# Attention projection spread over four units, FFN second product by tile over nine units from weights kept on chip

## The chip, the cores and the metric
One core of one Trainium2 chip. The metric is the device time of one execution in microseconds (us). Before the change: median of three runs 1482.06 us, lowest 1480.99, highest 1482.55. The engines named here: TensorE (PE in the profile, its weight loads PEld), VectorE (DVE), ScalarE (ACT), GpSimd (POOL), and SyncE (SP), which only issues DMAs.

## What is computed
Two gated layers on x of 8 x 256 rows of 512, here taken as 2048 rows, 16 tiles of 128. Layer 0 is a WKV recurrence and a ternary-weight FFN (`_L0_*`). Layer 1, in which nearly all of the change lies, is quantized cross-attention with 16 heads of 32 over 2048 keys and a ternary-weight gated FFN of width 1408:

```python
    # _L1_xattn_ref(x, cond, Wq, bq, Wkv, bkv, Wp, bp); here _layernorm(x) and ctx_2048
    q = (x @ Wq + bq).reshape(1, B * N, H, hd)
    kv = (cond @ Wkv + bkv).reshape(1, -1, 2, H, hd)
    ...
    q = _fq_sym(q, axis=-1); k = _fq_sym(k, axis=-1); v = _fq_sym(v, axis=2)
    attn = jax.nn.softmax(jnp.einsum('bhqd,bhkd->bhqk', q, k), axis=-1)
    attn = _fq_unsigned(attn, axis=-1)
    out = jnp.einsum('bhqk,bhkd->bhqd', attn, v)
    return out @ Wp + bp

    # _L1_ffn_ref(x, w1, w2, w3); _bitlinear(x, w) = x @ ternary(w).T
    hidden = jax.nn.sigmoid(_bitlinear(x, w1)) * _bitlinear(x, w2)
    return _bitlinear(hidden, w3)

    # each layer: x = x + tanh(g_xattn[i]) * xattn(layernorm(x)); x = x + tanh(g_ffn[i]) * ffn(layernorm(x))
```

## The kernel before
The program has four stages, each a block in which every engine runs its own instruction list, and engines meet through semaphores. `load_inputs`, `mixer_keys_and_values` and `bit_ffn_and_queries` (its tiles carry the prefix `fq_`) fill the first 500 us. They end with keys and values in SBUF and queries, up weights and down weights as scratch in HBM. The last stage, `attention_and_ffn` (prefix `at_`), takes the other two thirds of the time.

**Units and slots.** A unit is one tile of 128 query rows with one head: 16 x 16 = 256 units. Every engine walks the same list of slots; in slot s it does its share of unit s, or of an earlier unit by a fixed lag, and whatever else is due there by the constants at lines 1185 to 1210. For a unit: TensorE makes the scores, 128 x 2048, in two halves (L1412); VectorE evicts each half with a scale and keeps the row minimum (L1532); GpSimd makes the bias (L1617); ScalarE the exponential to uint8 (L1717); two slots later VectorE transposes it (L1541) into one of two buffers, SyncE writes that to HBM (L1362) and reads it back turned (L1369); four slots later GpSimd casts it to fp16 (L1626); six slots later TensorE weighs the values with it (L1425). TensorE can be at most one unit ahead of the evictions, since there are two score buffers: `scores` waits for `scaled` of the same half of the unit before.

**Per tile** (16 units): the outputs are scaled (L1635), turned (`turn_outputs`, L1437), projected and added. `project` makes five products into `pM`: the bias, as a row of fp32 under a matrix of ones (L1447), then the four parts of the contraction (L1448). In slots 26 and 27 of the tile each half takes one part. `gain` (L1644) adds the result to the rows in slot 29, VectorE takes the statistics in slot 33.

**Per group of two tiles** (32 units, the period of which the prediction speaks; a unit's place in it is s modulo 32): rows are normalized (`normalize_rows`, L1675), turned (`turn_rows`, L1459) and split into two fp16 parts. `up` (L1479) makes the two up products, eleven steps of two slots, from slot 56, into two PSUM banks `pG`; VectorE makes the hidden product (L1561), ScalarE and GpSimd its high and low fp16 parts (L1762, L1667). `down` (L1492) is the second product: for each of eleven weight pieces both tiles, two fp16 parts each, in seven slots from 81. Its first product waits for the low parts of all eleven pieces. `finish` (L1577) adds it to the rows, both tiles in slot 88.

**Weights on their way.** Up pieces (256 KB) and down pieces (128 KB) pass through eight places of 512 values in the free part of `X`, issued by SyncE in the same list as everything else, up pieces six slots ahead and down pieces four. Each load waits for the last user of its place:

```python
                position = up_position(grp, j)
                if position >= PLACES:
                    sp.wait_ge(*used(position - PLACES + 1))
```

SyncE issues one after the other, so what stands behind such a wait stands too. The slot order of each engine is written out by the `for s in range(SLOTS)` loops.

## Time and profile before
| | before |
|---|---|
| median of 3 runs | 1482.06 us |
| profiled execution | 1478.97 us |
| its span | 1477.2 us |
| granted TensorE clock, mean | 0.886 of full |
| busy: TensorE, VectorE, ScalarE, GpSimd | 1156.4, 1233.1, 993.8, 834.0 us |
| DMA | 272.65 MB, mean 185 GB/s |

The busy tenths of the page show the stages. Each digit is one fortieth of the span, some 37 us, and 9 means 90% or more:

```profile
PE   2788884699997188788788778778878888887886
PEld 1344442355553023234444444444444443553554
DVE  5899996678885299999989998998999998999711
ACT  3869975879994167766766765775766776676622
POOL 5445541111110267777876876776777777777731
PEclk9899996799999556668989999988998997999999
DMA  7655736514557355555656656656666756657633
```

The last stage begins at the fourteenth slice. In it VectorE is near full in every slice, TensorE and GpSimd at 60 to 80%, and the last two slices, after the last unit, are thin on all engines but TensorE. Of the costliest groups, these four carry the stage; the last two fields are busy time with the mean of one in ns, and idle time ahead with what ended most of it:

```profile
L1717 ACT ACTIVATE at_E<-at_SS,at_nbias 128x2048 uint8<-128x2048 f32 x256 | 512.6, 2002 | 274.1 <-POOL at_nbias L1617 273.8
L1532 DVE TENSOR_SCALAR_CACHE_REDUCE at_SS<-at_pS,NQS 128x1024 f32<-128x1024 f32 x512 | 634.7, 1267 | 48.4 <-PE at_pS L1412 47.9
L1626 POOL CAST at_ET<-at_EP 128x2048 f16<-128x2048 uint8 x256 | 483.7, 1890 | 39.6 <-DMA at_EP<-e_scratch 30.9
L1412 PE MATMUL at_pS<-KT,at_QT 128*128 128x512 bf16 x1024 | 357.8, 436 | 84.5 <-DVE at_SS L1532 56.5
```

### The profile page before, as it was taken

To read this page: it belongs to the slowest core of one execution; us is meant where nothing else is said; L and a number is where in the kernel's file an instruction comes from. 1 tells how busy PE (TensorE), PEld (TensorE's weight loads), DVE (VectorE), ACT (ScalarE), POOL (GpSimd) and SP (SyncE) were. 2 spreads that over 40 slices of the span, in tenths; PEclk is the share of its full clock that TensorE was granted. 3 is DMA by queue.
4 is the path that set the end of the run, shared out by engine and by line. 5 is a ranking of instruction groups with operands and counts; after the bars stand their busy time and mean duration, and the time that the engine had idled before them with its cause. 6 is when DMAs were issued, how large, how long until landed. Compare 5 with 4: busy or idle time off the path is not lost.

```text
span 1477.2 us, 26013 instructions
## 1 busy us (share of the span) xinstructions
PE 1156.4 (78%) x8944; PEld 627.0 (42%) x8944; DVE 1233.1 (83%) x2172; ACT 993.8 (67%) x1249; POOL 834.0 (56%) x868
## 2 busy tenths in 40 slices
PE   2788884699997188788788778778878888887886
PEld 1344442355553023234444444444444443553554
DVE  5899996678885299999989998998999998999711
ACT  3869975879994167766766765775766776676622
POOL 5445541111110267777876876776777777777731
PEclk9899996799999556668989999988998997999999
DMA  7655736514557355555656656656666756657633
GB/s 284 235 171 171 217 91 222 185 52 141 143 161 261 112 179 184 167 179 187 216 184 207 206 184 206 199 184 202 208 189 204 226 179 209 212 183 225 216 99 103
DMA packets 288741, 272.65 MB, mean 185 GB/s; under 512 B 59745, under 2 KB 226657, under 8 KB 285794
## 3 DMA queue, kind: packets, MB, share of 16 engines
q1 hardware_dynamic: 276642, 266.67, 56.9%
q10 hardware_dynamic: 11968, 4.33, 1.1%
q8 instruction: 71, 1.16, 0.3%
q14 instruction: 60, 0.49, 0.1%
HBM read 174.33 MB, written 96.60 MB: 183 GB/s over the span
## 4 chain that ended last, share of the span: by engine, by line
POOL 20%; issue 15%; PE 14%; DVE 12%; DMA 3%; ACT 1%; SPq 0%; POOLq 0%; DVEq 0%; ACTq 0%
POOL at_ET L1626 15%; DVE at_SS L1532 8%; PE at_pM L1448 3%; DVE at_EW L1541 3%; PE at_pS L1412 3%; PE at_pG L1479 3%; PE at_pG L1492 2%; POOL at_nbias L1617 2%; DMA at_EP<-e_scratch 2%; PE at_pO L1425 1%; POOL at_HT L1667 1%; PE at_pM L1447 1%; DMA e_scratch<-at_EW 1%; POOL at_ON L1635 1%; POOL at_OT L1675 0%
## 5 line engine op out<-in xcount | busy, mean ns | idle before, releaser
L1717 ACT ACTIVATE at_E<-at_SS,at_nbias 128x2048 uint8<-128x2048 f32 x256 | 512.6, 2002 | 274.1 <-POOL at_nbias L1617 273.8
L1532 DVE TENSOR_SCALAR_CACHE_REDUCE at_SS<-at_pS,NQS 128x1024 f32<-128x1024 f32 x512 | 634.7, 1267 | 48.4 <-PE at_pS L1412 47.9
L1626 POOL CAST at_ET<-at_EP 128x2048 f16<-128x2048 uint8 x256 | 483.7, 1890 | 39.6 <-DMA at_EP<-e_scratch 30.9
L1412 PE MATMUL at_pS<-KT,at_QT 128*128 128x512 bf16 x1024 | 357.8, 436 | 84.5 <-DVE at_SS L1532 56.5
L1425 PEld LDWEIGHTS at_pO<-VI,at_ET 128*128 128x128 f16 x4096 | 168.7, 99 | 226.7 <-POOL at_ET L1626 172.2
L1425 PE MATMUL at_pO<-VI,at_ET 128*128 128x32 f16 x4096 | 183.4, 180 | 102.1 <-POOL at_ET L1626 82.4
L1479 PE MATMUL at_pG<-X 128*128 128x256 f16 x1408 | 205.1, 275 | 16.0 <-DVE VM L1561 13.4
L1541 DVE STREAM_TRANSPOSE at_EW<-at_E 128x512 uint32<-128x512 uint32 x256 | 181.0, 707 | 17.5 <-DMA e_scratch<-at_EW 8.8
L1479 PEld LDWEIGHTS at_pG<-X 128*128 128x128 f16 x1408 | 134.6, 98 | 105.8 <-issue 38.6
L1617 POOL TENSOR_SCALAR at_nbias<-at_low 128x1 f32<-128x1 f32 x256 | 73.5, 287 | 181.6 <-DVE at_SS L1532 171.8
L1412 PEld LDWEIGHTS at_pS<-KT,at_QT 128*128 128x128 bf16 x1024 | 72.3, 101 | 162.8 <-DVE at_SS L1532 87.4
L1492 PE MATMUL at_pG<-X,at_HT 128*128 128x512 f16 x352 | 102.5, 416 | 5.4 <-POOL at_HT L1667 4.4
L1041 POOL TENSOR_SCALAR fq_moments<-fq_moments 128x1 f32<-128x1 f32 x16 | 3.6, 224 | 167.3 <-DVE fq_moments L1139 167.3
L1667 POOL TENSOR_TENSOR at_HT<-VM,at_HT 128x256 f16<-128x256 f32 x88 | 59.1, 672 | 42.9 <-ACT at_HT L1762 38.9
L364 POOL TENSOR_TENSOR KT<-KT,mx_C 128x512 f32<-128x512 f32 x32 | 46.9, 1487 | 61.7 <-ACT KT L427 61.7
L527 PE MATMUL mx_pV<-mx_wkv,mx_CV 128*128 128x512 f32 x128 | 69.7, 695 | 0.0
L1448 PE MATMUL at_pM<-at_wp,at_OT 128*128 128x512 f32 x128 | 69.1, 622 | 0.0
L1151 DVE TENSOR_REDUCE fq_small<-KT 128x1 f32<-128x2048 f32 x16 | 36.6, 2286 | 36.1 <-ACT KT L965 36.1
L823 PE MATMUL fq_pH<-KT,fq_XT 128*128 128x512 f16 x256 | 61.6, 393 | 6.5 <-ACT KT L965 5.4
L1561 DVE SCALAR_TENSOR_TENSOR VM<-VM,at_pG 128x256 f32<-128x256 f32 x88 | 34.4, 391 | 34.9 <-ACT VM L1756 34.9
L586 DVE TENSOR_TENSOR_SCAN KT<-mx_decays,KT 128x255 f32<-128x255 f32 x64 | 57.0, 930 | 6.0 <-POOL KT L364 6.0
L843 PE MATMUL fq_pO<-KT 128*128 128x512 f16 x256 | 60.1, 389 | 0.0
(210 smaller groups left out, 1691.1 us busy)
## 6 DMA issues: line engine op xcount, KB each, us to landing
e_scratch<-at_EW SPq DMA_DIRECT2D x256, 256.0 KB, 2.1
at_EP<-e_scratch SPq DMA_DIRECT2D x256, 256.0 KB, 3.1
X<-up_scratch SPq DMA_DIRECT2D x88, 256.0 KB, 3.3
fq_raw<-in_w SPq DMA_DIRECT2D x24, 704.0 KB, 5.6
VI<-in_w SPq DMA_DIRECT2D x16, 1024.0 KB, 6.5
X<-down_scratch SPq DMA_DIRECT2D x88, 128.0 KB, 2.9
kt_scratch<-mx_KTS SPq DMA_DIRECT2D x16, 512.0 KB, 4.9
KT<-kt_scratch SPq DMA_DIRECT2D x16, 512.0 KB, 9.0
```

What stands on the lines that cost most here:

```text
L527: ins = nc.tensor.matmul(out[:], rows(c), wkv[:, c, columns:columns + D], start=False, stop=(c == DC - 1))
L1412: ins = nc.tensor.matmul(pS[:, half, 512 * w:512 * w + 512], QT[:, i, :], g.KT[:, head_of(u), lo:lo + 512], start=True, stop=True)
L1425: ins = nc.tensor.matmul(o, ET[:, u % RING, k // 4, k % 4, :], g.VI[:, k, h * HD:(h + 1) * HD], start=(k == 0), stop=(k == NT - 1))
L1448: ins = nc.tensor.matmul(pM[:], OT[:, c, :], wp[:, c, :], start=False, stop=(c == DC - 1))
L1479: ins = nc.tensor.matmul(pG[:, j % 2, which * GROUP * P:(which + 1) * GROUP * P], weights, XT[:, v, c, :], start=(c + v == 0), stop=(c + v ...
L1492: ins = nc.tensor.matmul(pG[:, i, :], HT[:, v, j, i * P:(i + 1) * P], place(position), start=(j + v == 0), stop=(j + v == HC1))
L1532: nc.vector.tensor_scalar(SS[:, u % RING, half * HALF:(half + 1) * HALF], pS[:, half, :], g.NQS[:, q, h:h + 1], None, ALU.mult, ALU.min, a ...
L1541: nc.vector.transpose(EW[:, u % 2, :], E[:, u % 2, :].bitcast(U32)).then_inc(turned, 1)
L1617: nc.gpsimd.tensor_scalar(nbias[:, h:h + 1], low[:, h, 0:1], low[:, h, 1:2], LN255, ALU.min, ALU.add).then_inc(biased, 1)
L1626: nc.gpsimd.tensor_copy(ET[:, r].rearrange("p g k (a j) -> p g k a j", a=4), EP[:, r].bitcast(U8).rearrange("p (a g j k) -> p g k a j", a= ...
L1667: nc.gpsimd.tensor_tensor(HT[:, 1, j, :], HF[:, n % 2], HT[:, 0, j, :], ALU.subtract).then_inc(hlow, 1)
L1717: nc.scalar.activation(E[:, u % 2, :], SS[:, u % RING, :], ACT.Exp, bias=nbias[:, h:h + 1], scale=-1.0, accum_out=total[:, q % 2, h:h + 1] ...
```

## The change
Five edits, all but the second in the last stage:

1. The projection makes one part a unit, in the second half, in slots 26 to 29. `gain` moves from slot 29 to 31; the statistics stay in slot 33.
2. Its bias is held as three bf16 pieces in partitions 0, 32 and 64 of a bf16 tile (GpSimd makes them at the end of the stage before, in seven instructions), under a matrix of bf16 ones.
3. All down weights are loaded once, 1.44 MB, into a new tile `DW` right behind Wp. The eleven loads a group go, and the places hold up pieces only, four of them.
4. `down` takes the second tile first, all eleven pieces, then the first tile, 22 steps over nine slots from 79. The second tile's steps wait for the low part of their own piece only. `finish` and the store of the second tile stand in slots 84 and 85, those of the first in 88 and 89. The next group's first up products wait for both finishes.
5. The first tile's rows of a group are normalized in slot 46 and turned in slot 48, each one slot sooner.

```diff
-            sp.wait_ge(bp_blank, 1)
-            sp.dma_start(g.bp[0:1, :], bp.rearrange("(a n) -> a n", a=1)).then_inc(bp_in, 16)
+            sp.dma_start(bp_rows[:], bp.rearrange("(a n) -> a n", a=1).broadcast_to([P, D])).then_inc(bp_in, 16)
...
+            pool.wait_ge(centered, NT)
+            pool.wait_ge(bp_blank, 1)
+            pool.wait_ge(bp_in, 16)
+            for k in range(2):
+                nc.gpsimd.tensor_copy(bp_piece[:], bp_rows[:]).then_inc(bp_cut, 1)
+                pool.wait_ge(bp_cut, 3 * k + 1)
+                nc.gpsimd.tensor_copy(g.bp[32 * k:32 * k + 1, :], bp_rows[32 * k:32 * k + 1, :]).then_inc(bp_cut, 1)
+                pool.wait_ge(bp_cut, 3 * k + 2)
+                nc.gpsimd.tensor_tensor(bp_rows[:], bp_rows[:], bp_piece[:], ALU.subtract).then_inc(bp_cut, 1)
+                pool.wait_ge(bp_cut, 3 * k + 3)
+            nc.gpsimd.tensor_copy(g.bp[64:65, :], bp_rows[64:65, :]).then_inc(bp_cut, 1)
...
-GAIN_AT = PROJECT_AT + 3
-STATS_AT = GAIN_AT + 4
-NORMALIZE_AT = (WINDOW + 15, WINDOW + 19 - 16)
-X_TURN_AT = (WINDOW + 17, WINDOW + 21 - 16)
+GAIN_AT = PROJECT_AT + DC + 1
+STATS_AT = GAIN_AT + 2
+NORMALIZE_AT = (WINDOW + 14, WINDOW + 19 - 16)
+X_TURN_AT = (WINDOW + 16, WINDOW + 21 - 16)
 UP_AT = WINDOW + 24
-DOWN_AT = UP_AT + 2 * HC1 + 3
-PAIR = 8
+DOWN_AT = UP_AT + 2 * HC1 + 1
+DRAWS = 9
+FINISH_AT = (DOWN_AT + DRAWS, DOWN_AT + DRAWS // 2 + 1)
...
-            return sum(PROJECT_AT + 2 + q * HEADS <= s for q in range(NT))
+            return sum(PROJECT_AT + DC + q * HEADS <= s for q in range(NT))
...
-            if not 0 <= grp < NT // GROUP or r >= PAIR - 1:
+            if not 0 <= grp < NT // GROUP or r >= DRAWS:
                 return []
-            step, count = 2 * r + half, 2 * HC1
-            return [(grp, i // 2, i % 2) for i in range(step * count // STEPS, (step + 1) * count // STEPS)]
+            step, count = 2 * r + half, GROUP * HC1
+            return [(grp, 1 - n // HC1, n % HC1) for n in range(step * count // (2 * DRAWS), (step + 1) * count // (2 * DRAWS))]
...
-                position = up_position(grp, j)
-                if position >= PLACES:
-                    sp.wait_ge(*used(position - PLACES + 1))
-                sp.dma_start(place(position, 0, 2 * D), up_scratch[j]).then_inc(w_in[position % PLACES], 16)
-
-            def load_down(grp, j):
-
-                position = down_position(grp, j)
-                sp.wait_ge(*used(position - PLACES))
-                sp.dma_start(place(position), down_scratch[:, j * D:(j + 1) * D]).then_inc(w_in[position % PLACES], 16)
+                n = grp * HC1 + j
+                if n >= PLACES:
+                    sp.wait_ge(upped, n - PLACES + 1)
+                sp.dma_start(place(n), up_scratch[j]).then_inc(w_in[n % PLACES], 16)
...
             sp.dma_start(wp[:], Wp).then_inc(wp_in, 16)
+            sp.dma_start(DW[:], down_scratch).then_inc(dw_in, 16)
...
-                    nc.tensor.matmul(pM[:], g.ones[:], g.bp[:], start=True, stop=False)
+                    pe.wait_ge(ones_made, 1)
+                    nc.tensor.matmul(pM[:], ones[:], g.bp[:], start=True, stop=False)
...
                     elif grp:
-                        pe.wait_ge(final, (grp - 1) * GROUP + j + 1)
+                        pe.wait_ge(final, grp * GROUP)
...
-            def down(grp, j, i):
-
-                position = down_position(grp, j)
-                if i == 0:
-                    pe.wait_ge(w_in[position % PLACES], loads_on(position) * 16)
-                if j == 0 and i == 0:
-                    pe.wait_ge(hlow, (grp + 1) * HC1)
+            def down(grp, i, j):
+
+                if grp == 0 and i == 1 and j == 0:
+                    pe.wait_ge(dw_in, 16)
+                if i == 1:
+                    if j == 0:
+                        pe.wait_ge(hidden, grp * HC1 + HC1 - 1)
+                    pe.wait_ge(hlow, grp * HC1 + j + 1)
+                elif j == 0:
+                    pe.wait_ge(hidden, (grp + 1) * HC1)
...
-                    for step in range(2):
-                        q = tile_due(s, PROJECT_AT + step)
-                        if q is not None:
-                            project(q, 2 * step + half)
+                    if half:
+                        for c in range(DC):
+                            q = tile_due(s, PROJECT_AT + c)
+                            if q is not None:
+                                project(q, c)
```

TensorE's list at a projection that stands beside up products (third query tile), before. `at_pM<-bp,ones` is the bias product, `at_pM<-at_wp,at_OT` a part, `at_pS` scores, `at_pG<-X` up products, `at_pO` weighing:

```order
L1425 MATMUL at_pO<-VI,at_ET 128x32 x8
L1447 MATMUL at_pM<-bp,ones 128x512
L1448 MATMUL at_pM<-at_wp,at_OT 128x512
L1412 MATMUL at_pS<-KT,at_QT 128x512 x2
L1479 MATMUL at_pG<-X 128x256 x4
L1425 MATMUL at_pO<-VI,at_ET 128x32 x8
L1448 MATMUL at_pM<-at_wp,at_OT 128x512
L1412 MATMUL at_pS<-KT,at_QT 128x512 x2
L1479 MATMUL at_pG<-X 128x256 x4
L1425 MATMUL at_pO<-VI,at_ET 128x32 x8
L1448 MATMUL at_pM<-at_wp,at_OT 128x512
```

and with the change:

```order
L1411 MATMUL at_pO<-VI,at_ET 128x32 x8
L1434 MATMUL at_pM<-bp,ones 128x512
L1435 MATMUL at_pM<-at_wp,at_OT 128x512
L1398 MATMUL at_pS<-KT,at_QT 128x512 x2
L1465 MATMUL at_pG<-X 128x256 x4
L1411 MATMUL at_pO<-VI,at_ET 128x32 x8
L1398 MATMUL at_pS<-KT,at_QT 128x512 x2
L1465 MATMUL at_pG<-X 128x256 x4
L1411 MATMUL at_pO<-VI,at_ET 128x32 x8
L1435 MATMUL at_pM<-at_wp,at_OT 128x512
```

Two half units of scores, up products and weighing now stand between parts, where one stood; the bias and the first part come one half unit later, in the second half of slot 26.

TensorE's list at the first down products of a group (`at_pG<-X,at_HT` before, `at_pG<-at_DW,at_HT` after; `at_pM<-ident,at_OT` is the turning of the rows), before:

```order
L1425 MATMUL at_pO<-VI,at_ET 128x32 x8
L1412 MATMUL at_pS<-KT,at_QT 128x512 x2
L1492 MATMUL at_pG<-X,at_HT 128x512 x2
L1425 MATMUL at_pO<-VI,at_ET 128x32 x8
L1459 MATMUL at_pM<-ident,at_OT 128x128 x2
L1412 MATMUL at_pS<-KT,at_QT 128x512 x2
L1492 MATMUL at_pG<-X,at_HT 128x512 x4
L1425 MATMUL at_pO<-VI,at_ET 128x32 x8
L1459 MATMUL at_pM<-ident,at_OT 128x128 x2
```

and with the change:

```order
L1411 MATMUL at_pO<-VI,at_ET 128x32 x8
L1398 MATMUL at_pS<-KT,at_QT 128x512 x2
L1481 MATMUL at_pG<-at_DW,at_HT 128x512 x2
L1411 MATMUL at_pO<-VI,at_ET 128x32 x8
L1398 MATMUL at_pS<-KT,at_QT 128x512 x2
L1481 MATMUL at_pG<-at_DW,at_HT 128x512 x2
L1411 MATMUL at_pO<-VI,at_ET 128x32 x8
L1398 MATMUL at_pS<-KT,at_QT 128x512 x2
L1481 MATMUL at_pG<-at_DW,at_HT 128x512 x2
L1411 MATMUL at_pO<-VI,at_ET 128x32 x8
L1446 MATMUL at_pM<-ident,at_OT 128x128 x2
```

The down products start four half units sooner, stand two to a half where they alternated between two and four, and the turned rows come two halves sooner.

SyncE's list where the next group's first up piece is loaded (`X<-up_scratch`; `X<-down_scratch` is a down piece, `e_scratch<-at_EW` the write of a transposed unit, `at_EP<-e_scratch` its read), before:

```order
L1369 DMA at_EP<-e_scratch 128x4x128
L1344 DMA X<-up_scratch 128x1024
L1350 DMA X<-down_scratch 128x512
L1362 DMA e_scratch<-at_EW 128x512
L1369 DMA at_EP<-e_scratch 128x4x128
L1350 DMA X<-down_scratch 128x512 x2
L1362 DMA e_scratch<-at_EW 128x512
L1369 DMA at_EP<-e_scratch 128x4x128
```

and with the change:

```order
L1358 DMA at_EP<-e_scratch 128x4x128
L1338 DMA X<-up_scratch 128x1024
L1351 DMA e_scratch<-at_EW 128x512
L1358 DMA at_EP<-e_scratch 128x4x128
L1351 DMA e_scratch<-at_EW 128x512
L1358 DMA at_EP<-e_scratch 128x4x128
```

The down pieces are gone from it; the up load keeps its place between a unit's read and the next unit's write.

## Rows read from the trace of the kernel before

**Rows 1.** The page's chain by line: engine, tile, line, share of the span.
```profile
POOL at_ET L1626 15%; DVE at_SS L1532 8%; PE at_pM L1448 3%; DVE at_EW L1541 3%; PE at_pS L1412 3%; PE at_pG L1479 3%; PE at_pG L1492 2%; POOL at_nbias L1617 2%; DMA at_EP<-e_scratch 2%; PE at_pO L1425 1%; POOL at_HT L1667 1%; PE at_pM L1447 1%; DMA e_scratch<-at_EW 1%; POOL at_ON L1635 1%; POOL at_OT L1675 0%
```

**Rows 2.** Groups on VectorE, 606 to 1390 us: busy, mean ns, idle ahead.
```profile
L1532 DVE TENSOR_SCALAR_CACHE_REDUCE at_SS<-at_pS,NQS 128x1024 f32<-128x1024 f32 x447 | 554.8, 1267 | 44.2 <-PE at_pS L1412 43.7
L1541 DVE STREAM_TRANSPOSE at_EW<-at_E 128x512 uint32<-128x512 uint32 x223 | 157.7, 707 | 8.8 <-DMA e_scratch<-at_EW 8.8
```

**Rows 3.** One period: length, busy PE PEld DVE ACT POOL, clock, DMA.
```profile
711.38:824.60 113.22, 92.87 (x896) 52.94 (x896) 105.24 (x182) 77.34 (x95) 84.30 (x88) 0.94 0.64 200
```

**Rows 4.** Timeline of VectorE, units 30, 31, 0: start us, duration us, engine, operation.
```profile
932.86 1.28 DVE L1532 TENSOR_SCALAR_CACHE_REDUCE at_SS<-at_pS,NQS 128x1024 f32<-128x1024 f32 x1
...
935.87 1.28 DVE L1532 TENSOR_SCALAR_CACHE_REDUCE at_SS<-at_pS,NQS 128x1024 f32<-128x1024 f32 x1
...
939.21 1.28 DVE L1532 TENSOR_SCALAR_CACHE_REDUCE at_SS<-at_pS,NQS 128x1024 f32<-128x1024 f32 x1
```

**Rows 5.** Timeline of TensorE at a projection; brackets hold the idle time before.
```profile
969.57 0.36 PE L1425 MATMUL at_pO<-VI,at_ET 128*128 128x32 f16 x8 [1.73 <-POOL at_ET L1626]
...
972.55 1.12 PE L1447 MATMUL at_pM<-bp,ones 128*128 128x512 f32 x2
973.51 1.02 PE L1448 MATMUL at_pM<-at_wp,at_OT 128*128 128x512 f32 x2
974.37 0.59 PE L1412 MATMUL at_pS<-KT,at_QT 128*128 128x512 bf16 x2
...
975.44 1.10 PE L1448 MATMUL at_pM<-at_wp,at_OT 128*128 128x512 f32 x2
976.38 0.59 PE L1412 MATMUL at_pS<-KT,at_QT 128*128 128x512 bf16 x2
```

**Rows 6.** Timeline of VectorE at the same projection.
```profile
975.00 1.28 DVE L1532 TENSOR_SCALAR_CACHE_REDUCE at_SS<-at_pS,NQS 128x1024 f32<-128x1024 f32 x1 [1.09 <-PE at_pS L1412]
...
977.01 1.28 DVE L1532 TENSOR_SCALAR_CACHE_REDUCE at_SS<-at_pS,NQS 128x1024 f32<-128x1024 f32 x1 [0.72 <-PE at_pS L1412]
...
981.04 1.28 DVE L1532 TENSOR_SCALAR_CACHE_REDUCE at_SS<-at_pS,NQS 128x1024 f32<-128x1024 f32 x1 [0.60 <-PE at_pS L1412]
```

**Rows 7.** Timeline of TensorE after the last unit.
```profile
1422.28 0.65 PE L1492 MATMUL at_pG<-X,at_HT 128*128 128x512 f16 x2 [2.20 <-POOL at_HT L1667]
...
1436.78 19.37 PE L1479 MATMUL at_pG<-X 128*128 128x256 f16 x176 [0.94 <-DVE X L1577]
1458.35 9.66 PE L1492 MATMUL at_pG<-X,at_HT 128*128 128x512 f16 x44 [2.20 <-POOL at_HT L1667]
```

**Rows 8.** Stretches of 2 us, columns as in rows 3, units 13 to 16.
```profile
984.00:986.00 2.00, 1.81 (x16) 0.96 (x16) 2.00 (x6) 1.44 (x1) 1.70 (x2) 1.00 0.86 266
...
990.00:992.00 2.00, 1.50 (x19) 0.89 (x20) 2.00 (x5) 0.25 (x1) 1.91 (x3) 0.50 0.80 248
```

**Rows 9.** Timeline of VectorE, its longest wait at unit 18.
```profile
1002.96 1.28 DVE L1532 TENSOR_SCALAR_CACHE_REDUCE at_SS<-at_pS,NQS 128x1024 f32<-128x1024 f32 x1 [1.99 <-PE at_pS L1412]
```

**Rows 10.** Waits of SyncE's queue, whole span: total us, times, longest us.
```profile
SPq L1344 <- PE at_pG L1492: 43.3, 11, 9.0
```

**Rows 11.** DMA issues: the load of Wp, KB, us to landing.
```profile
at_wp<-in_Wp SPq DMA_DIRECT2D x1, 1024.0 KB, 5.1
```

**Rows 12.** Timeline of VectorE, first transpose of the last stage.
```profile
515.34 0.71 DVE L1541 STREAM_TRANSPOSE at_EW<-at_E 128x512 uint32<-128x512 uint32 x1 [6.62 <-ACT at_E L1717]
```

**Rows 13.** Timeline of GpSimd, first row of the last stage.
```profile
499.45 0.10 POOL L1605 MEMSET at_power<- 128x1 f32 x1 [34.68 <-POOLq L697]
```

**Rows 14.** Group on GpSimd, 0 to 100 us: a subtraction of twice the width.
```profile
L151 POOL TENSOR_TENSOR st_bias<-st_bias,st_piece 128x1024 f32<-128x1024 f32 x1 | 2.1, 2122 | 0.1
```

**Rows 15.** Timeline of GpSimd: a projected tile is added to its rows.
```profile
990.41 1.27 POOL L1644 TENSOR_TENSOR X<-X,at_ON 128x512 f32<-128x512 f32 x1
```

**Rows 16.** Timeline of VectorE after the last unit, the last finish.
```profile
1468.05 1.41 DVE L1577 SCALAR_TENSOR_TENSOR X<-at_pG,at_half_gate,X 128x512 f32<-128x512 f32 x2 [11.03 <-PE at_pG L1492]
```

**Rows 17.** Waits of 606 to 1390 us: total us, times, longest us.
```profile
PE at_pO L1425 <- POOL at_ET L1626: 73.8, 86, 2.3
```

72 lines of the change are left out of this document (30 added, 42 removed).

## The prediction, made before the changed kernel was run

> **What bounds the kernel now.** I read the views in this order: granted clock and span, the chain of waits, the grouped instructions of VectorE over the long middle of the program, then its timeline, and the timelines of TensorE and SyncE at each place where VectorE stood still. The profiled execution took 1478.97 us, of which 1477.2 are its span; the median of the runs shown is 1482.06, 0.2% more, and I carry that 3.1 us over unchanged.
>
> The chain names GpSimd's cast of the weights to fp16 first, with 15% of the span, and VectorE's eviction with 8% [rows 1]. That is a poor guide here, because the chain follows whichever of two engines in step released the other last. The busy table says more: in one period of 32 units (two query tiles), 113.22 us long, VectorE is busy 105.24, TensorE 92.87, GpSimd 84.30 [rows 3]. When nothing stops it, VectorE starts an even unit every 3.01 us and an odd one, which also holds the product of the hidden rows, every 3.34 us, with no gap [rows 4]. So the floor of a period is what VectorE has to do, about 105.3, and everything above it is a gap on VectorE. From 606 to 1390 us its gaps are 44.2 us ahead of evictions, nearly all for the scores of TensorE, and 8.8 ahead of the transposes, for the write of the buffer they fill [rows 2]. The change leaves VectorE's work as it is; it can earn only these gaps, and something after the last unit.
>
> In the timeline the gaps come back at the same places of every period. With units counted in a period: 10 to 12 and 26 to 28 (the projection), 17 and 18 (turning the rows), 21 and 22 (the write), 23 and 24 (end of the second product).
>
> **Projection.** Ahead of it a half unit of TensorE (two scores, four up products, eight weighing products) takes 975.44 - 974.37 = 1.07 us; one part of the projection adds 976.38 - 975.44 = 0.94, so 2.01 a half and 4.0 a unit, against 3.01 to 3.34 on VectorE. The bias product in fp32 adds 973.51 - 972.55 = 0.96 to the first part [rows 5]. The price stands in VectorE's gaps: 1.09, 0.72 and 0.60 for one tile of a period [rows 6], and 0.66, 0.72 and 0.60 for the other. Over all tiles I add up 30.9 us. After the change a unit holds one part: 1.07 + 2.01 = 3.08 us, against 3.17 on VectorE as a mean of odd and even. It fits with 0.1 us to spare a unit. The bias in bf16 is a single pass over 512 columns; 44 products of that width, two bytes an element, take 9.66 us [rows 7], so 0.22 instead of 0.96. TensorE comes to this place late, since it waited 1.73 us for the cast [rows 5]; moved through by hand, the scores of unit 11 arrive about 0.2 us late once, and then no more. I keep 0.2 a tile, 3 us: the term is -27.9 us. Its ends: -30.9 if all goes, and about -13 if the first gap's cause (below) stays.
>
> **Second product and turned rows.** Between unit 13, where the up products end, and unit 17, where the down products begin, TensorE has only scores and weighing. The granted clock falls there, from 1.00 in 984 to 986 us to 0.50 in 990 to 992, the lower of the two levels, 1.2 GHz [rows 8]. At that clock it meets the first down products with the transposes, and VectorE waits 1.99 us in one unit [rows 9]; over the periods I add up 10.0. Now the down products start at unit 15, so the thin stretch is one unit instead of three, and they come one tile of 128 rows after the other, 22 in 18 halves instead of in 14. A half then weighs as much as one with up products (two of 0.22 for four of 19.37 / 176 = 0.11 [rows 7]), and under those the clock was at the higher level, 2.4 GHz. With two transposes of a quarter of the columns, now a unit sooner, at no more than 0.22 each, such a half has 1.07 + 0.44 = 1.5, a unit 3.0. I keep 2.5 of the 10.0: -7.5. Ends: -10, and a loss, priced as the first rival. The same thinning ends most of the gaps at units 23 and 24, where most halves held two down steps; they are what remains of the 44.2, about 4: -2.5, ends -4 and 0.
>
> The Trainium skill speaks against a thinner product: "TensorE: Matmul & The Clock Gate", Part 1 on the clock gate, has it that the lower clock is the default and activity releases it. Read so, spreading the same products over more units lowers activity and might hold the clock down; that is the first rival. The trace has the up stretch at the same density and at full clock.
>
> **Loads.** The second product's weights were fetched 11 pieces a group; now all 1.44 MB lie on chip from one transfer. SyncE issues in order. Before, the load of the next group's first up weights waited for down products that free their place, 43.3 us in 11 times [rows 10], and behind it in the queue stood the write of the transposed weights, for which VectorE then waited: the 8.8 us. Now that load waits for up products long done. I take -7.8, ends -8.8 and 0. The single transfer stands behind that of the projection's weights, 1024 KB in 5.1 us [rows 11]; GpSimd scales them before its first bias, and VectorE stands 6.62 us for that chain [rows 12]. If the two transfers shared the engines evenly, the start would slip by up to 1.44 / 1.05 x 5.1 = 7.0 us; if the first goes ahead, 0. The nearest row is the lone transfer, so I take 0.5.
>
> The Trainium skill, "DMA: Bandwidth & Descriptors", Queues, rings and completion order, says descriptors of one row are consumed in ring order on each engine. By that alone the start would slip by nothing; none of the rows above shows two such transfers back to back.
>
> **Bias pieces.** Seven small GpSimd instructions are added ahead of the last stage. The subtraction of the first stage, twice as wide, took 2.12 us [rows 14], so they cost between 0 and 7 x 2.12 = 15 us, inside an idle stretch of 34.68 us of that engine [rows 13]: 0 on the path. If that cover were gone they would cost some 6. A set of ones in bf16 costs one more memset, 0.1.
>
> **Gain and statistics.** Adding the projected rows moves two units later, statistics stay at unit 33 (17 and 1 in the period). It takes 1.27 us at the end of a GpSimd unit [rows 15]; VectorE reads the sum one even unit later, 3.01 us [rows 4], where there were three units between. From the timeline I estimate less than 1 us to spare. I put 1.5 us in for this and for what I miss, ends 0 and 10.
>
> **After the last unit.** Down products of the seventh group began at 1422.28, after 2.20 us of waiting for the last low part, and the last group's up products at 1436.78 [rows 7]. Now the first tile's products ask only for the piece that they use, start about when the projection ends, near 1419.5 (it ends 1 us later, as its last part stands behind more up products), and need 9.66, eight transposes of at most 0.22 (1.8) and a finish of 0.7, so the up products start near 1431.7: 5.1 us sooner. In the last group the same wait of 2.20 goes, and one finish of two stands behind the last product (1.41 for both [rows 16]): 2.9. I take 7.0 of 8.0; ends -9 and -3.
>
> **Sum.** -27.9 - 7.5 - 2.5 - 7.8 + 0.5 + 1.5 - 7.0 = -50.7. From 1478.97 that gives 1428.3, and on the scale of the median 1431.
>
> **Rivals.** (1) The clock falls under the thin down products and stays low. For it: the fall before unit 17. Against: one thin unit instead of three. A half unit with a step then takes twice 1.07, so 4.3 a unit against 3.17 on VectorE, for some three units a period, and the transposes keep their gap: 3.4 + 1.3 more than I forecast, over seven periods about 30: 1461. (2) The cast sets the pace. TensorE waits 73.8 us for it, 86 times [rows 17]. If shorter work only makes TensorE wait longer for the cast, the first gap of each tile (1.09 or 0.66) stays, 13 us, and some of the others: 1431 + 17 = 1448. Against: GpSimd is idle in a quarter of a period. (3) The other side: GpSimd normalizes a unit sooner, and asks for the second tile's projection, whose last part is now in unit 13 instead of 11, one unit ahead. If TensorE is late there, GpSimd stops, with it the bias, the exponential and the cast that TensorE waits for. Each round costs a unit of 3 us; 51 / 8 = 6.4 us a period would eat all, so it decides from the third round: 3 x 3.17 x 8 = 76, time 1507. Against: TensorE runs about a unit ahead of GpSimd everywhere in the trace. (4) Nothing of it shows, as the gaps only move to the next instruction: 1482.
>
> **Chances.** Forecast 0.65 (1421 to 1441), cast 0.15, clock 0.13, stall on GpSimd 0.04, no change 0.03. Range 1420 to 1456: the lower end has all gaps and 8 us of the tail gone, the upper takes in the cast rival and half of the clock rival. What this measurement can tell from no change is 0.2%, about 3 us: faster 0.93, same 0.03, slower 0.04.
>
> **What would show it.** Right: periods of about 107 us with VectorE still busy 105; no gap above 0.3 us at units 10 to 12 and 26 to 28; no transposes waiting for the write; no waits of SyncE's up loads for down products; clock 0.95 or more in units 14 to 20; the last group's up products starting near 1436.8 - 50.7 + 2.5 = 1388.6 us (2.5 of the gain come behind that). Wrong: a clock of 0.5 there; scores late by the same 0.6 after a wait for the cast; GpSimd waiting for the projection ahead of normalizing; the first transposes later than 515 us by more than 1 us.

## The result, and the profile after

The changed kernel took 1414.31 us, the median of four executions (1412.05 to 1416.9), against 1482.3 for the kernel before: ratio 0.954 (95% interval 0.952 to 0.956), 68 us less. The forecast was 1431 with a range from 1420 to 1456. So it was faster, and by 17 us more than forecast. Repeated in the first experiment, it took 1411.49. One execution in what follows is disturbed, of 2116 us in the last kernel; its ratio leaves it out, its median of 1404.87 holds it and would be 1404.65 without.

| | before | after |
|---|---|---|
| profiled execution, its span | 1478.97, 1477.2 us | 1416.9, 1415.1 us |
| granted clock, mean | 0.886 | 0.909 |
| VectorE busy | 1233.1 us | 1231.0 us (87%) |
| scores late for VectorE | 47.9 us | 8.3 us |
| weights' cast late for the DMA that feeds it | 30.9 us | 4.7 us |

The chain of the page after, which answers to [rows 1]; GpSimd's cast had led VectorE there by 15% to 8%:

```profile
DVE at_SS L1522 16%; POOL at_ET L1619 13%; DVE at_EW L1531 6%; PE at_pG L1465 3%; POOL at_nbias L1610 2%; PE at_pG L1481 1%; POOL at_HT L1660 1%; PE at_pS L1398 1%; DVE VM L1551 1%; DMA at_EP<-e_scratch 1%; PE at_pM L1435 1%; DVE X L1567 1%; POOL at_ON L1628 1%; PE at_pO L1411 1%; DVE X L1558 1%
```

VectorE's two groups from unit 32 to the last but a few (607 to 1336 us), as in [rows 2], and one period, as in [rows 3]:

```profile
L1522 DVE TENSOR_SCALAR_CACHE_REDUCE at_SS<-at_pS,NQS 128x1024 f32<-128x1024 f32 x446 | 552.1, 1269 | 6.3 <-PE at_pS L1398 5.5
L1531 DVE STREAM_TRANSPOSE at_EW<-at_E 128x512 uint32<-128x512 uint32 x223 | 158.8, 712 | 0.0
```

```profile
711.70:816.60 104.90, 85.95 (x896) 50.64 (x895) 104.35 (x182) 77.11 (x94) 84.21 (x88) 1.00 0.64 202
```

The gaps ahead of evictions fell from 44.2 to 6.3 us, those ahead of the transposes from 8.8 to nothing, and a period from 113.2 to 104.9 us. That VectorE's busy time in it fell too, from 105.24 to 104.35, for the same 182 instructions, is a first hint at what the sum had missed.

TensorE at a projection, against [rows 5]:

```profile
1163.86 0.38 PE L1434 MATMUL at_pM<-bp,ones 128*128 128x512 bf16 x1
1164.08 1.02 PE L1435 MATMUL at_pM<-at_wp,at_OT 128*128 128x512 f32 x2
1164.94 0.59 PE L1398 MATMUL at_pS<-KT,at_QT 128*128 128x512 bf16 x2
...
1168.02 0.59 PE L1398 MATMUL at_pS<-KT,at_QT 128*128 128x512 bf16 x2
```

The first scores after one part stand at 1164.94 and after the next at 1168.02, so a unit takes 3.08 us, as worked out. The bias product takes 1164.08 - 1163.86 = 0.22, also as worked out. TensorE's waits for the cast, for which [rows 17] had 73.8 us, 86 times:

```profile
PE at_pO L1411 <- POOL at_ET L1619: 61.9, 81, 1.7
```

The clock in units 14 and 17 of a period; between such units [rows 8] had fallen to 0.50; the value behind GpSimd's busy time is the clock:

```profile
858.25:861.25 3.00, 1.83 (x14) 0.77 (x14) 3.00 (x6) 2.36 (x3) 2.74 (x3) 1.00 0.45 143
...
867.59:872.01 4.42, 3.15 (x36) 1.60 (x36) 4.39 (x11) 2.27 (x4) 3.81 (x6) 1.00 0.72 223
```

After the last unit, TensorE as in [rows 7] and VectorE's last finish as in [rows 16], which was one instruction group of 1.41 us after 11.03:

```profile
1366.32 1.46 PE L1481 MATMUL at_pG<-at_DW,at_HT 128*128 128x512 f16 x6
...
1377.79 19.37 PE L1465 MATMUL at_pG<-X 128*128 128x256 f16 x176 [0.94 <-DVE X L1567]
1397.00 9.66 PE L1481 MATMUL at_pG<-at_DW,at_HT 128*128 128x512 f16 x44
```

```profile
1406.70 0.75 DVE L1567 SCALAR_TENSOR_TENSOR X<-at_pG,at_half_gate,X 128x512 f32<-128x512 f32 x1 [4.00 <-PE at_pG L1481]
```

The down products follow the projection without a wait, and the last group's no longer wait 2.20 us. The last group's up products begin at 1377.79, where 1388.6 was forecast.

### The profile page after: what moved, and what is told of

The parts are those of the page before. It is cut to its first block, busy times and chain, and to the rows that moved or that the text cites. A ratio compares the mean times of both kernels' runs of the same rounds, so it can differ in the third digit from the quotient of the medians.

```text
span 1415.1 us, 25903 instructions
## 1 busy us (share of the span) xinstructions
PE 1113.4 (79%) x8928; PEld 614.4 (43%) x8928; DVE 1231.0 (87%) x2172; ACT 993.3 (70%) x1249; POOL 839.6 (59%) x876
## 3 DMA queue, kind: packets, MB, share of 16 engines
q1 hardware_dynamic: 264256, 256.83, 56.9%
## 4 chain that ended last, share of the span: by engine, by line
DVE 24%; POOL 17%; issue 14%; PE 7%; DMA 1%; SPq 0%; ACT 0%; POOLq 0%; DVEq 0%
DVE at_SS L1522 16%; POOL at_ET L1619 13%; DVE at_EW L1531 6%; PE at_pG L1465 3%; POOL at_nbias L1610 2%; PE at_pG L1481 1%; POOL at_HT L1660 1%; PE at_pS L1398 1%; DVE VM L1551 1%; DMA at_EP<-e_scratch 1%; PE at_pM L1435 1%; DVE X L1567 1%; POOL at_ON L1628 1%; PE at_pO L1411 1%; DVE X L1558 1%
## 5 line engine op out<-in xcount | busy, mean ns | idle before, releaser
L1398 PE MATMUL at_pS<-KT,at_QT 128*128 128x512 bf16 x1024 | 341.5, 419 | 79.2 <-DVE at_SS L1522 50.8
L1411 PEld LDWEIGHTS at_pO<-VI,at_ET 128*128 128x128 f16 x4096 | 164.6, 98 | 198.1 <-POOL at_ET L1619 154.6
L1481 PE MATMUL at_pG<-at_DW,at_HT 128*128 128x512 f16 x352 | 95.4, 382 | 0.0
```

What stands on the lines that cost most here:

```text
L1398: ins = nc.tensor.matmul(pS[:, half, 512 * w:512 * w + 512], QT[:, i, :], g.KT[:, head_of(u), lo:lo + 512], start=True, stop=True)
L1411: ins = nc.tensor.matmul(o, ET[:, u % RING, k // 4, k % 4, :], g.VI[:, k, h * HD:(h + 1) * HD], start=(k == 0), stop=(k == NT - 1))
L1481: ins = nc.tensor.matmul(pG[:, i, :], HT[:, v, j, i * P:(i + 1) * P], DW[:, j * D:(j + 1) * D], start=(j + v == 0), stop=(j + v == HC1))
```

## Where the 62 us came from

I timed every unit by the start of its first eviction, and compared the profiled executions place by place. Two words recur: the bracket is the idle time that a view prints ahead of an instruction, and the pitch of a unit is the time from its first eviction to that of the next unit. A place in a period is what it was in the prediction; the first eviction, unit 0, starts at 502.5 and 504.9 us.

| place | forecast | measured |
|---|---|---|
| projection: units 9 to 13 and 25 to 29 | -27.9 | -29.5 |
| turned rows: units 14 to 20 | -7.5 | -11.0 |
| write, end of the second product: units 21 to 24 | -10.3 | -15.3 |
| gain, statistics and the rest | +1.5 | 0 |
| all units | -44.2 | -55.8 |
| up to the first eviction | +0.5 | +2.4 |
| after the last unit | -7.0 | -8.7 |
| sum | -50.7 | -62.1 |

In the change one finish of two moved from unit 24 to unit 19, 0.66 us of pitch in each of six periods. It is neither gain nor loss, so these 3.9 us are taken out of both lines: uncorrected, they read -7.1 and -19.2. "Turned rows" in the forecast stood at units 17 and 18, and the sum's 10.3 are its 2.5 and 7.8.

**Theory A**, formed on this table: the gaps were found and named rightly, but an idle bracket is not the price of a gap. What a gap costs is how much later the next unit starts, and that is more than the idle time. **Theory B**: the mechanisms and sizes hold, and the rest is the scatter of single executions. Beside these stood the rivals of the prediction, above all the cast (C) and the clock.

## The experiments

Ratios are to the kernel before on the same chip, in brackets their 95% intervals. Units (first to last eviction) and tail (behind it) are differences of the profiled executions to before's, in us; what is left of a span's difference, -3.2 to +2.8, stands ahead of the first eviction.

| kernel | median us | ratio | units | tail |
|---|---|---|---|---|
| changed, again | 1411.49 | 0.952 [0.949, 0.956] | -57.0 | -8.7 |
| before + projection | 1455.9 | 0.983 [0.980, 0.987] | -25.2 | +0.4 |
| before + bias | 1465.68 | 0.991 [0.988, 0.993] | -14.1 | +0.5 |
| before + weights on chip | 1463.25 | 0.988 [0.984, 0.991] | -12.2 | -3.4 |
| these three together | 1425.87 | 0.962 [0.959, 0.965] | -51.2 | -1.8 |
| the three + products to nobody | 1421.21 | 0.958 [0.955, 0.961] | -56.9 | -1.7 |
| the three + sooner turn | 1420.86 | 0.958 [0.955, 0.961] | -58.6 | -3.9 |
| changed, down in seven units | 1415.1 | 0.955 [0.952, 0.958] | -57.8 | -7.1 |
| the same, turn late | 1424.1 | 0.958 [0.956, 0.960] | -51.6 | -4.6 |
| changed, turn late | 1413.68 | 0.954 [0.951, 0.957] | -55.5 | -8.9 |
| changed, projection in two units | 1441.54 | 0.973 [0.969, 0.976] | -27.6 | -8.3 |
| changed, division late | 1409.54 | 0.951 [0.949, 0.954] | -60.8 | -8.7 |
| changed, scaling late | 1410.16 | 0.948 [0.945, 0.951] | -61.1 | -8.3 |
| changed, both late | 1404.87 | 0.947 [0.945, 0.950] | -65.3 | -8.7 |

### The changed kernel again

> The changed kernel again, unaltered, so that its median is known better. Theory A (the gaps of VectorE were worth more than their idle brackets: a place costs the difference between its unit pitch and the undisturbed pitch) and theory B (my forecast was right in its mechanisms and 11 us of the 17 us miss lie in the draw of single profiled executions) differ here. A: 1414 us, ratio 0.954, both within 0.15%. B: the ratio comes nearer to 0.960, 1423 us.

The ratio lies at 0.952. Theory B falls, as it wanted 0.960: the larger part of the missing gain is in the kernel, not in the draw. The scatter is not nothing, though. The five executions ran from 1406.9 to 1416.0.

### Projection alone, bias alone

```diff
-GAIN_AT = PROJECT_AT + 3
-STATS_AT = GAIN_AT + 4
+GAIN_AT = PROJECT_AT + DC + 1
+STATS_AT = GAIN_AT + 2
...
-                    for step in range(2):
-                        q = tile_due(s, PROJECT_AT + step)
-                        if q is not None:
-                            project(q, 2 * step + half)
+                    if half:
+                        for c in range(DC):
+                            q = tile_due(s, PROJECT_AT + c)
+                            if q is not None:
+                                project(q, c)
```

> The kernel before with one projection part a unit alone (the bias product still in fp32, the gain two units later). Theory A: the two projection places of a period, units 9 to 13 and 25 to 29, carry 29.5 us by their pitches; the fp32 bias product makes one unit a tile 0.74 us heavier, 3.82 us against 3.17 on VectorE, and 14 tiles x 0.6 = 8 us of it remain: 1482 - 21 = 1461 us. Theory B (idle brackets, a tenth kept back): 30.9 us of gaps, the same 8 remain and 3 more are kept: 1482 - 20 + 0 = 1462 us, so the two agree here. Rival C, the cast sets the first gap of each tile: 13 us more stay, 1474 us.

```diff
-                    nc.tensor.matmul(pM[:], g.ones[:], g.bp[:], start=True, stop=False)
+                    nc.tensor.matmul(pM[:], ones[:], g.bp[:], start=True, stop=False)
```

(here `ones` and `g.bp` are bf16, the bias in three pieces as in the change)

> The kernel before with the bias in bf16 pieces alone, the projection still in two units. The first half of each tile gets 0.74 us lighter. Theory A and B: the first gap (1.09 or 0.66 us) goes in 14 tiles, 14 x 0.7 = 10 us: 1472 us. Rival C, the first gap is set by the wait for the cast and not by the product: it stays, and TensorE only waits longer: 1482 us.

By the medians both earned more than expected: 26 instead of 21 us, and 16 instead of 10; by the profiled spans it was 25.9 and 14.0. VectorE's first row with a gap at a projection, with the projection alone and then with the bias alone:

```profile
962.60 1.28 DVE L1533 TENSOR_SCALAR_CACHE_REDUCE at_SS<-at_pS,NQS 128x1024 f32<-128x1024 f32 x1 [0.85 <-PE at_pS L1412]
```

```profile
968.02 1.28 DVE L1546 TENSOR_SCALAR_CACHE_REDUCE at_SS<-at_pS,NQS 128x1024 f32<-128x1024 f32 x1 [0.36 <-PE at_pS L1425]
```

With the bias alone the first gap is 0.36 us where [rows 6] had 1.09: it shrank by 0.73, what the product lost. Rival C would have kept it; the cast doesn't set it. With the projection alone one gap a tile is left, 0.85 or 0.57 us, and its cause, the fp32 bias, gives it its size. These two places hold 33.8 us in all, as the run with three edits shows below; I had taken the changed kernel's 29.5 for it in the expectation. Of the bias run's 14.1 us, 9.1 stand at the projection. The other 5 stand at units 17 and 18, whose gap came in two periods instead of five; why is told with the clock.

### Weights on chip alone

```diff
-                position = up_position(grp, j)
-                if position >= PLACES:
-                    sp.wait_ge(*used(position - PLACES + 1))
+                if n >= PLACES:
+                    sp.wait_ge(upped, n - PLACES + 1)
...
+            sp.dma_start(DW[:], down_scratch).then_inc(dw_in, 16)
```

> The kernel before with the second product's weights kept on chip alone, its order as before. Theory B: the 8.8 us of gaps ahead of the transposes go and nothing else: 1474 us. Theory A: units 21 to 24 of a period carry 19.2 us by their pitches, of which the write is the larger part, as the lateness of the transposes is handed on to the evictions behind them: 12 us, 1470 us. Rival D: the gaps move to the scores of the same units, since TensorE's down products are heavy there: 1480 us or more. The start is unmoved in each.

18.8 us by the medians and 16.8 by the profiled spans, more than any theory had. Of the 16.8, 15.2 stand in units 21 to 24, where the brackets of before sum to 13.3, 3.4 behind the last unit and 1.2 ahead of the first eviction; 2.9 are lost at the projection, where in two periods unit 9 ran at a clock of 0.66 and 0.67 and VectorE waited, and which comes back below. Here are VectorE's evictions around the transpose that waits for the write, kernel before, units 21 to 24 of one period (columns as in [rows 4]):

```profile
1128.04 1.28 DVE L1532 TENSOR_SCALAR_CACHE_REDUCE at_SS<-at_pS,NQS 128x1024 f32<-128x1024 f32 x1
1129.25 0.09 DVE L1532 DVE_READ_ACCUMULATOR at_SS<-at_pS,NQS 128x1 f32 x1
1130.38 0.71 DVE L1541 STREAM_TRANSPOSE at_EW<-at_E 128x512 uint32<-128x512 uint32 x1 [1.04 <-DMA e_scratch<-at_EW]
...
1132.19 1.28 DVE L1532 TENSOR_SCALAR_CACHE_REDUCE at_SS<-at_pS,NQS 128x1024 f32<-128x1024 f32 x1
...
1135.80 1.28 DVE L1532 TENSOR_SCALAR_CACHE_REDUCE at_SS<-at_pS,NQS 128x1024 f32<-128x1024 f32 x1
...
1138.01 1.28 DVE L1532 TENSOR_SCALAR_CACHE_REDUCE at_SS<-at_pS,NQS 128x1024 f32<-128x1024 f32 x1 [0.31 <-PE at_pS L1412]
...
1139.88 1.27 DVE L1532 TENSOR_SCALAR_CACHE_REDUCE at_SS<-at_pS,NQS 128x1024 f32<-128x1024 f32 x1
```

and the same with the weights on chip:

```profile
1120.67 1.28 DVE L1502 TENSOR_SCALAR_CACHE_REDUCE at_SS<-at_pS,NQS 128x1024 f32<-128x1024 f32 x1
1121.88 0.08 DVE L1502 DVE_READ_ACCUMULATOR at_SS<-at_pS,NQS 128x1 f32 x1
1121.88 0.71 DVE L1511 STREAM_TRANSPOSE at_EW<-at_E 128x512 uint32<-128x512 uint32 x1
...
1123.68 1.28 DVE L1502 TENSOR_SCALAR_CACHE_REDUCE at_SS<-at_pS,NQS 128x1024 f32<-128x1024 f32 x1
...
1127.29 1.28 DVE L1502 TENSOR_SCALAR_CACHE_REDUCE at_SS<-at_pS,NQS 128x1024 f32<-128x1024 f32 x1
...
1130.95 1.28 DVE L1502 TENSOR_SCALAR_CACHE_REDUCE at_SS<-at_pS,NQS 128x1024 f32<-128x1024 f32 x1
```

Unit 21 takes 1132.19 - 1128.04 = 4.15 us with a bracket of 1.04, and 1123.68 - 1120.67 = 3.01 without: the gap costs 1.14. Unit 23 takes 4.08 with a bracket of 0.31 and 3.66 without: 0.42. Each bracket leaves out 0.10. The rows show why: on an undisturbed VectorE an instruction starts before the row of the one ahead ends. The transpose starts at 1121.88, 1.21 us after an eviction whose row is 1.28 long, together with the small read of the accumulator. After a stall this overlap is gone: in before the bracket is counted from the end of the small read, 1129.25 + 0.09 = 1129.34, while an undisturbed transpose would have started at 1129.25. That is 0.09 of the 0.10. The Trainium skill, "Perfetto Trace Analysis", Optimizing Scalar/DVE Operations, says that a part of the profiled latency, the write's acknowledgement, overlaps the next instruction. The trace agrees that rows overlap, with 0.07 us of the 1.28; that this part is the acknowledgement, no row shows.

The whole gives the same number. From unit 4 to unit 255 the kernel before has 75 brackets of 54.6 us together, the changed kernel 9 of 5.5. So 49.1 us of brackets went, and the time went down by 55.7: 6.6 us more over 66 gaps, 0.10 each. The other runs say the same: the kernel with three edits has 61 gaps less than before, 46.2 us of brackets less and 51.6 us of time less from unit 4 on, 0.09 each. This is the larger step on which the forecast missed.

There is a second reading in these rows. The gap of unit 23 is ahead of scores of TensorE, and I had laid it on dense down steps. Here the down steps are as dense and it is gone. The late write had made TensorE late too. These TensorE rows stand at that place, before and with the weights on chip:

```profile
1136.78 0.75 PE L1425 MATMUL at_pO<-VI,at_ET 128*128 128x32 f16 x24 [1.78 <-ACT at_ON L1725]
```

```profile
1126.89 0.75 PE L1397 MATMUL at_pO<-VI,at_ET 128*128 128x32 f16 x24 [0.39 <-ACT at_ON L1695]
```

Three groups of eight weighing products stand together in both, behind a copy of ScalarE. Before, TensorE waited 1.78 us there, with the weights on chip 0.39, and only the longer wait reached VectorE. What I booked as two causes (7.8 and 2.5) was one.

### The three together, and the clock

The kernel with these three edits keeps the second product in its old order; it is the changed kernel less nine units, tile by tile, and sooner turn.

> The changed kernel with the second product in its old order (seven units, five steps of 128 rows side by side) and the rows turned where they were: projection one part a unit, bias in bf16 pieces and weights on chip together. Alone, over the profiled execution before, the three gave 25.9, 14.0 and 16.8 us. Theory A (places are independent, each is worth its pitches): projection places all, 29.5; units 21 to 24, 15.2; behind the last unit 3.4: 1482 - 48 = 1434 us, and the gap of the transposes at units 17 and 18 stays, with a granted clock of 0.5 at units 14 to 17. Theory B (the terms of my sum for these parts): 27.9 + 7.8 - 0.5: 1447 us. Rival C (TensorE's lightening by the bias also spares the clock's fall in most periods, as in the run with the bias alone): 5 us less than A, 1429 us.

It took 1425.9, less than all three expectations. All 33.8 us of the projection places are earned here, 4.3 more than I had put in for them, 15.2 of units 21 to 24, and 2.6 of units 17 and 18; what is left stands in these two. Two of its periods, unit 17 each (columns as in [rows 3]):

```profile
976.63:981.90 5.27, 4.63 (x30) 2.35 (x30) 3.96 (x9) 2.53 (x3) 4.87 (x7) 0.58 0.77 243
...
1082.65:1086.72 4.07, 3.38 (x30) 1.79 (x30) 3.88 (x8) 1.62 (x1) 3.91 (x4) 0.91 0.71 224
```

At a clock of 0.58 the unit takes 5.27 us, at 0.91 it takes 4.07. Over its six full periods unit 17 ran at 0.54 to 0.58 five times, with 1.1 to 1.5 us of gap each time, and once at 0.91, with none. Unit 16 ran at 0.50 to 0.64 every time. The next kernel fills the thin units:

```diff
+                    fill, r = divmod(s - UP_AT - 2 * HC1, WINDOW)
+                    if 0 <= fill < NT // GROUP and r < 3 and s < UNITS:
...
+                        for v in range(2):
+                            nc.tensor.matmul(pG[:, 1, :], QT[:, s % HEADS, :], g.KT[:, head_of(s), 0:512], start=True, stop=True)
```

> The kernel with the three parts but the old order of the second product (measured 1425.9 us), and in each half of the three thin units, 14 to 16 of a period, two score-like products of 512 columns whose results nobody reads. It tells whether the low clock makes the gap at units 17 and 18 (6.5 us of idle, 1.1 to 1.5 a period, in the five periods in which unit 17 ran at 0.54 to 0.58). Theory A (the clock): granted clock 1.00 in units 14 to 18, the gap goes and with it 6.5 to 7.6 us: 1418 us. Rival (the gap comes of the amount of work, four transposes and two or three steps in one half, at any clock): the gap stays, 1426 us or, if the added products delay TensorE, more.

```profile
972.20:976.28 4.08, 3.22 (x30) 1.79 (x30) 3.88 (x8) 1.62 (x1) 3.92 (x4) 1.00 0.69 210
```

More work on TensorE, and the kernel is faster in its units by 5.7 us: the clock is 1.00 in units 8 to 20 of all six periods, and unit 17 takes 4.08 each time. So the low clock makes this gap. By medians the gain is 4.7 us (0.962 to 0.958, with intervals that overlap); the profiles carry the verdict.

### Which edit took the gap away

First the sooner turn alone, on top of the three edits:

```diff
-NORMALIZE_AT = (WINDOW + 15, WINDOW + 19 - 16)
-X_TURN_AT = (WINDOW + 17, WINDOW + 21 - 16)
+NORMALIZE_AT = (WINDOW + 14, WINDOW + 19 - 16)
+X_TURN_AT = (WINDOW + 16, WINDOW + 21 - 16)
```

> The same kernel with the three parts, where the rows are turned a unit sooner, in unit 16, and the second product stays as it was from unit 17 on. The clock still falls in units 14 to 16, but transposes and down products no longer meet. Theory A (meeting at the low clock is what costs): at 1.2 GHz unit 16 holds scores, weighing and transposes, 0.2 to 0.3 us of gap, the 1.5 of unit 17 goes: 1426 - 6 = 1420 us. Rival (the steps of the second product at the low clock cost by themselves): the gap shrinks to half, 1423 us.

```profile
1179.35:1182.62 3.27, 3.27 (x25) 1.95 (x25) 3.10 (x8) 2.70 (x4) 3.00 (x4) 0.50 0.48 148
1182.62:1187.02 4.40, 4.40 (x38) 2.14 (x37) 4.37 (x8) 2.20 (x3) 3.53 (x5) 0.74 0.65 197
```

The sooner turn alone does it as well, and leaves the clock low in five of six periods. In the one shown it is 0.50 in unit 16, which takes 3.27 instead of 3.01, and 0.74 in unit 17, which takes 4.40 as it does at 1.00 in the changed kernel. The transposes and the down products no longer meet. That its units read -58.6 against -55.8 of the changed kernel is not the turn's doing: 4.3 us of the difference stand at the projection, where this profile has no fall of the clock at unit 9 and the changed kernel's has three. In units 14 to 24 it earned 24.6 us and the changed kernel 26.3; some 1.3 of these 1.7 are unit 16 at the low clock.

The other edits of the second product, seven units instead of nine, with the sooner turn and without, and nine units with the late turn:

```diff
-DOWN_AT = UP_AT + 2 * HC1 + 1
-DRAWS = 9
+DOWN_AT = UP_AT + 2 * HC1 + 3
+DRAWS = 7
```

> The changed kernel with its down products tile by tile as they are now, but in seven units from unit 17 of a period on instead of nine from unit 15, and the finishes as late as that needs. Theory A: the three thin units are back, the clock falls to 0.5 in units 14 to 17, a gap at units 17 and 18 as before, 7 us, and two steps a half push TensorE over VectorE's pace at some units up to 24, 3 us; the stretch behind the last unit is a little longer: 1411.5 + 10 = 1422 us. Rival: one tile's steps at a time, without twice five transposes' worth of work beside them, let TensorE catch up in spite of the clock: 1414 us.

> The changed kernel with its down products tile by tile in seven units from unit 17 on, and the rows turned a unit later, as before. The clock falls in units 14 to 16, and transposes and steps meet in unit 17. Theory A (meeting at the low clock is what costs, whatever the order of the steps): the gap is back wherever unit 17 runs at 0.50 to 0.60, 1.1 to 2.0 us a period, up to six periods: 1415.1 + 6 = 1421 us. Rival (the tile-by-tile order had removed it): as with seven units and the sooner turn, 1415 us.

> The changed kernel with the first tile's rows normalized and turned one unit later, as before. Theory A: the transposes then meet the down products already begun, at a clock of 1.00, and VectorE's pace of 3.2 us a unit leaves room for both: the same within 2 us, 1411 to 1414 us. Rival: GpSimd's normalizing now stands in a unit with the statistics of the other tile or TensorE meets transposes and steps at once, and the gap of unit 17 comes back, 1 us a period: 1419 us.

With seven units and the sooner turn, the clock falls in four of six full periods and no gap above 0.17 us is at unit 17 in them. The rival of that expectation was right in its number. Its reason, the order of the steps, was wrong, as the next kernel shows. With seven units and the late turn the gap is back, wherever unit 17 is slow and nowhere else; two periods of that kernel, unit 17:

```profile
871.14:875.22 4.08, 3.44 (x31) 1.79 (x30) 3.88 (x8) 1.62 (x1) 3.92 (x4) 0.91 0.69 217
...
975.93:981.56 5.63, 5.00 (x30) 2.55 (x30) 3.96 (x9) 2.64 (x4) 5.23 (x7) 0.54 0.74 236
```

With nine units and the late turn the clock stays at 1.00 in units 14 to 20 and the gap is gone too. So there were two remedies in the change, each enough by itself: nine units keep the clock up, and the sooner turn takes away what the low clock does, but for 0.26 us a period. The tile-by-tile order does neither in the units. It pays behind the last unit: from the start of unit 255 to the end it takes 83.2 us in the kernel with the sooner turn alone, 80.0 with seven units tile by tile, and 78.4 in the changed kernel.

### The projection in two units again

```diff
-GAIN_AT = PROJECT_AT + DC + 1
-STATS_AT = GAIN_AT + 2
+GAIN_AT = PROJECT_AT + 3
+STATS_AT = GAIN_AT + 4
```

(with `project(q, 2 * step + half)` in both halves, as before)

> The changed kernel with the projection in two units a tile again, its bias in bf16. In the run with the bias alone the gaps of VectorE at these places summed to 22 us (0.36, 0.72 and 0.60 a tile and some of the last units). Theory A: 13 tiles x 1.7 us by pitch, 22 us more than now: 1433 us. Theory B (brackets, of which some were said not to return): 18 us: 1429 us. Rival: with TensorE less busy before and behind, it runs ahead and swallows the first gap: 13 x 1.3 = 17, 1428 us or less.

27 to 30 us more by the ratios of the runs, against an expectation of 22, 18 or 17: a miss for all three. In the profiles its units from 4 on take 28.6 us more than the changed kernel's, and its brackets sum to 24.4 more, in 45 gaps more: 0.09 each, the known price. By places, 22.7 of the 28.6 stand at the projection, which theory A had at 22. The rest, which I had left out, is 6.1 us at unit 16, where the rows are turned now: it has a gap in every one of the six full periods, and in two of them a clock of 0.66 and 0.81 besides.

### What the changed kernel still loses

In three of its periods VectorE waits in units 9 and 10. TensorE there, then VectorE, and the clock:

```profile
1158.34 0.37 PE L1411 MATMUL at_pO<-VI,at_ET 128*128 128x32 f16 x8 [1.73 <-POOL at_ET L1619]
...
1158.93 1.06 PE L1398 MATMUL at_pS<-KT,at_QT 128*128 128x512 bf16 x2
```

```profile
1160.03 1.28 DVE L1522 TENSOR_SCALAR_CACHE_REDUCE at_SS<-at_pS,NQS 128x1024 f32<-128x1024 f32 x1 [0.58 <-PE at_pS L1398]
...
1162.36 1.28 DVE L1522 TENSOR_SCALAR_CACHE_REDUCE at_SS<-at_pS,NQS 128x1024 f32<-128x1024 f32 x1 [1.03 <-PE at_pS L1398]
```

```profile
1158.00:1161.00 3.00, 2.66 (x25) 1.77 (x26) 2.42 (x5) 2.09 (x2) 2.46 (x3) 0.61 0.68 215
```

TensorE has waited 1.73 us for the cast. Two score products then take 1.06 us, where they took 0.59 at full clock, and VectorE waits 0.58 and 1.03. The wait alone is not enough for this gap: the same 1.73 us stand at unit 9 of all six full periods of this profile, and in the three where the clock stays at 1.00 VectorE has no gap there. In the repeated run the clock falls in two of six.

The first edit below puts GpSimd's division of the outputs behind the cast in its unit; the second moves the scaling of the projection's weights out of the start:

```diff
-                q = tile_due(s, DIVIDE_AT)
-                if q is not None:
-                    normalize_outputs(q)
...
+                q = tile_due(s, DIVIDE_AT)
+                if q is not None:
+                    normalize_outputs(q)
```

> The changed kernel where GpSimd divides the outputs of a tile behind the cast in its unit instead of ahead of it. In the changed kernel's trace TensorE waits in unit 9 of a period for the copy that follows the division (1.09 us) and for the cast (1.73), the granted clock falls to 0.66 to 0.68 in three of six periods, and VectorE waits 4.6 us there. Theory A: the cast comes 1 us sooner, both the clock's fall and the gap of units 9 and 10 go: 1411.5 - 4.6 = 1407 us. Rival: the division comes later and with it the output turn and the projection; TensorE waits for the copy instead, the gap stays: 1412 us or up to 3 more.

```diff
-            for c in range(DC):
-                nc.gpsimd.tensor_scalar(wp[:, c, :], wp[:, c, :], g.VS[:, c:c + 1], None, ALU.mult).then_inc(wp_scaled, 1)
...
+                if 6 <= s < 6 + 2 * DC and s % 2 == 0:
...
+                    c = (s - 6) // 2
+                    nc.gpsimd.tensor_scalar(wp[:, c, :], wp[:, c, :], g.VS[:, c:c + 1], None, ALU.mult).then_inc(wp_scaled, 1)
```

> The changed kernel with only the scaling of the projection's weights moved into units 6, 8, 10 and 12 of the first period. The gap of VectorE in unit 2 is 6.5 us. Theory A: it goes, four small gaps of 0.4 us come at the units with a scaling: 1411.5 - 6.5 + 1.8 = 1407 us. Rival: as the two moves together gave 1404.9 and the late division alone 1409.5, only 4.6 of the 6.5 arrive: 1407 to 1408 us; or nothing does, as TensorE is then the next at the same place: 1412 us.

> As the run with the late division, and the scaling of the projection's weights on GpSimd is moved out of the start of the stage into units 6, 8, 10 and 12 of the first period. VectorE stands 6.5 us in unit 2 of the stage for the exponential behind that scaling. Theory A: these 6.5 us go too: 1407 - 6.5 = 1400.5 us. Rival: the start is bound by the gate weights' path and not by GpSimd, or the scaling then delays casts in units 6 to 12 by as much: 1406 us.

```profile
1016.23:1120.56 104.33, 86.31 (x894) 51.06 (x894) 104.14 (x184) 77.11 (x95) 84.24 (x87) 1.00 0.66 208
```

With the late division the gaps of units 9 and 10 are gone in every period, and so is the clock's fall there; a period takes 104.33 us with VectorE busy 104.14. Over this kernel and the last one together, 12 full periods hold neither a wait of that length at unit 9 nor the fall. Its units earn 5.0 us over the changed kernel's (-60.8 against -55.8) and 3.8 over those of its repeat; the medians, 1409.5 against 1411.5 and 1414.3 in other comparisons, agree in sign and are too coarse to size it. The late scaling takes the 6.5 us ahead of the first transpose away and pays back 2.1 in four gaps of 0.41 or 0.42, 0.52 or 0.53 each by pitch. Alone it gave 1410.16 us, between its theory and the last of its rivals. Both together gave 1404.87 us, ratio 0.947 [0.945, 0.950]: faster than the changed kernel by 11.8 us of span in the profiles (1403.3 against 1415.1), of which 2.3 stand ahead of the first eviction and are not its doing, and by 7 to 9 in the medians. The changed kernel's two intervals begin at 0.949 and 0.952, so one overlaps with this one by 0.001 and the medians alone show the gain narrowly.

## Why the prediction missed, step by step

- **What bounds the kernel.** Right: VectorE's work is the floor and the gaps are what can be earned. But the floor of 105.3 us was read as busy time in a period full of gaps, and it is 104.3. The hint was in the two views: busy time counts each row to its end, and rows overlap only where VectorE doesn't stall.
- **Price of a gap: failed.** The sum took idle brackets. 49.1 us of brackets were 55.7 us of time, at 0.10 for each of 66 gaps. These 6.6 us are the larger part of the 11.6 missed in the units. The range had the same fault: its lower end took every gap at its bracket, 53.0 us, and 8 of the tail, 61 in all, while the profiled span fell by 62.1 with 5.5 us of brackets still standing.
- **What was kept back: too much.** The forecast, with the 1.5 us it put in for the gain, let 44.2 of the 54.6 us go and 10.4 stay. 5.5 stayed, 4.9 of them at units 9 to 11 in three periods, by a wait for the cast with a fall of the clock behind it. The cast rival holds there in part only, since the same wait without the fall costs nothing. The 10.4 - 5.5 = 4.9 us make the rest of the miss.
- **Projection.** Mechanism and both durations (3.08 a unit, 0.22 for the bias) held. The term was 27.9, the trace has 29.5, and 33.8 were there to be had.
- **Second product and turned rows.** That the low clock causes the gap held, though only together with the transposes, and that one thin unit keeps the clock up held too. The size was off, 7.5 for 11.0. What I hadn't seen is that the sooner turn would have done by itself. The first rival, a fall of the clock under thinner down products, didn't come. The clock is 1.00 in units 14 to 17 of all six full periods; in one of them it was 0.71 in unit 18 and 0.79 in unit 19, which took 0.2 us longer and had no gap. In the other kernels it fell in or behind three units with neither product, in most periods, and not behind a single one. The rule of the Trainium skill, "TensorE: Matmul & The Clock Gate", Part 1, that activity releases the higher clock, agrees with the added products that held it at 1.00; what didn't follow from it here is that products spread over more units would lose it.
- **Gaps at units 23 and 24: failed in its cause.** They came of the late write, not of dense steps.
- **Loads.** The queue's wait was named rightly: VectorE's transposes no longer wait for the write. In the long middle SyncE's up loads had waited 30.8 us for down products (560 to 1390 us), and now wait 0.8 for up products (560 to 1336). With the former point the term is 15.3, against 10.3. The single transfer cost nothing that the trace shows. These are the two transfers, KB and us to landing:

```profile
at_DW<-down_scratch SPq DMA_DIRECT2D x1, 1408.0 KB, 9.3
...
at_wp<-in_Wp SPq DMA_DIRECT2D x1, 1024.0 KB, 5.0
```

  The first, issued 0.47 us ahead of the second, landed in 5.0 us where [rows 11] had 5.1 alone, and the first transpose waits 6.49 where [rows 12] had 6.62. The rule of the Trainium skill, "DMA: Bandwidth & Descriptors", Queues, rings and completion order, that descriptors are consumed in ring order on each engine, agrees with that. The first transpose starts at 517.61, 2.3 us later than before, which the prediction had named as a sign of being wrong. But the first eviction, ahead of it, is later by as much (2.4), and over all traces of this study, whose programs ahead of the stage hardly differ, that eviction stands anywhere between 499.3 and 505.3. Three kernels without the transfer lie between 501.4 and 502.5, so a small cost of it can't be told from this scatter.
- **Bias pieces.** They cost nothing; the seven instructions take 0.60 to 1.47 us each, and end at 473.02; GpSimd then idles 28.89:

```profile
472.42 0.60 POOL L1056 CAST bp<-fq_bp_rows 1x512 bf16<-1x512 f32 x1
501.90 0.10 POOL L1596 MEMSET at_power<- 128x1 f32 x1 [28.89 <-POOLq L697]
```

- **Gain and statistics.** Forecast 1.5, found none: the gap of 0.16 us appears only where the turn is late.
- **After the last unit.** Down products begin without a wait, 5.6 us are earned up to the up products (forecast 5.1) and 3.1 behind them (2.9). The whole, 8.7, is nearer to the undiscounted 8.0 than to 7.0.
- **The scale.** I added 3.1 us for before's profile being below its median. The profile after lies 2.6 above its own. Together that is 5.7 of the 17 us, and no trace could have told it; it belonged in the range, whose lower end I had set at 1420.

## What to carry to other kernels

Price a gap by the pitch of the unit that holds it against the pitch of one without, not by the idle bracket, and read the floor from an undisturbed stretch. Where two causes stand in one place in time, ask first whether the later is the earlier one handed on. A fall of the clock costs only where TensorE's heavy work meets it: keep it from falling, or move the work away; one of the two is enough.

## What the runs showed of the hardware

- VectorE's rows overlap: an eviction of 1.28 us releases the next instruction after 1.21, and a stall loses about 0.10 us beside its bracket.
- Idle products raised the speed of the whole: four more products of 512 columns in each of three units kept the clock at 1.00 and saved 5.7 us of units. The clock fell to 0.50 after units with scores and weighing alone (TensorE busy 1.40 us of the 3.01 of unit 14, kernel before). It also fell to 0.66 to 0.68 behind a wait of 1.73 us for the cast, in three of six periods of the changed kernel; in the other three the same wait was followed by no fall.
- Executions of one kernel differ by a per cent, and the mean granted clock goes with it: 37 executions of the kernel before in these comparisons, on two chips, ran from 1473.07 us (clock 0.892) to 1488.99 (0.885), with a correlation of -0.67. The periods of single profiles show the likely reason, the same unit at 0.54 in one period and 0.91 in the next. Why one period falls sooner than another was not settled.
